# Turning attention probabilities with VectorE and SBUF transfers in place of TensorE transposes

## The diff under test

VectorE transposes the normalised probabilities in 32x32 pieces from SBUF to SBUF (`turn`), into the space of `xprob`. A turned piece stands on the partitions of its queries; SyncE moves each to the partitions of its keys with SBUF-to-SBUF transfers (`move`): for each group of eight heads, ten transfers of 32 partitions by 1 KB, the pieces on and under the diagonal. Those above stay zero from one memset. TensorE's transposes and their four PSUM uses go. `pv(u)` waits for its ten transfers; the exponentials of the cross attention that write `xprob` wait for them too. The order within the slot and the bank plan are changed, two copies move from VectorE to ScalarE, `x1` is dropped in favour of `x1c`. Besides, the first 7 blocks of rows get a buffer of their own (`xg_first`), loaded in the last slot of attention.

```diff
-        probT = sb("probT", [128, 4, 4, S])
+        probT = sb("probT", [128, 2, 4, 8, 32])
...
+        turned = [xprob[:, 2 * u:2 * u + 2].rearrange("p a g s -> p (a g s)").rearrange("p (i h q) -> p i h q", i=4, q=32)
+                  for u in range(2)]
...
+        MOVES = 16 * 10
+
         @block.sync
         def _(sp):
+            def move(s, b, u):
+                sp.wait_ge(turns, 4 * b + 2 * u + 2)
+                for ik in range(4):
+                    for iq in range(ik, 4):
+                        sp.dma_start(probT[32 * ik:32 * ik + 32, u, iq].rearrange("p h q -> p (h q)"),
+                                     turned[u][32 * iq:32 * iq + 32, ik].rearrange("p h q -> p (h q)")).then_inc(moved[u], 16)
...
+                    for u in range(2):
+                        move(s, k, u)
+                if isinstance(s, int) and s == B + 2:
+                    sp.wait_ge(scattered[0], 16 * 2 * plan.size[0])
+                    sp.dma_start(xg_first[:], placed[0][0:AHEAD * 128, :].rearrange("(n p) d -> p n d", p=128)).then_inc(first_loaded, 16)
...
+                if on(f):
+                    rope_add(f, 1)
                 if on(k):
                     norm_fill(k, 2)
                     norm_fill(k, 3)
                 if on(f):
                     rope_sin(s, 2)
-                    rope_add(f, 1)
...
-            def xexp_fill(s, b, n):
+            def xexp_fill(s, b, k, n):
                 name = f"a.S{n}"
+                wait(act, moved[n // 2], MOVES * (min(k + 1, B) if isinstance(k, int) else k + 1))
...
+            def turn(s, b, c, n):
+                u, r = divmod(n, 2)
+                dve.wait_ge(normed, 4 * b + n + 1)
+                if r == 0:
+                    wait(dve, moved[u], MOVES * b)
+                    wait(dve, ring.filled[ring.bank(f"k.OT{u}")], ring.count(s - 1, f"k.OT{u}"))
+                    if on(c):
+                        filled(dve, s, f"c.PT{2 * u + 1}")
+                nc.vector.transpose(turned[u][:, :, 4 * r:4 * r + 4, :], prob[:, n].rearrange("p h (i q) -> p i h q", q=32)).then_inc(turns, 1)
...
                 def pv(u):
-                    for r in range(2):
-                        drained(pe, s, f"k.PT{2 * u + r}")
+                    pe.wait_ge(moved[u], MOVES * (k + 1))
                     dst = free(f"k.OT{u}")
                     for j in range(4):
                         for r in range(2):
                             h = 2 * (4 * u + j) + r
                             last = nc.tensor.matmul(dst[64 * r:64 * r + 64, j * S:(j + 1) * S],
-                                                    v[q][:, h * DK:(h + 1) * DK], probT[:, 2 * u + r, j, :],
+                                                    v[q][:, h * DK:(h + 1) * DK], probT[:, u, :, 4 * r + j, :],
                                                     start=True, stop=True)
```

More of the change, by code:

```diff
@@ L29 @@
 SINKHORN_ITERS = 3
+AHEAD = 7
 class SlotRing:
@@ L98, in decoder_layer @@
         scattered = [sem(f"scattered{g}") for g in range(plan.groups)]
+        xg_first = keep("xg_first", [128, AHEAD, ROW])
+        first_loaded = sem("first_loaded")
         f_loaded = sem("f_loaded")
@@ L107, in decoder_layer @@
                         [(temp_sb[:], temp), (eidx_sb[:], eidx)], tri, ones, fw_hi, fw_lo, fwo_sb,
-                        f_loaded, fo_loaded, f_hi, f_lo, fwg, fwp, fwo, plan, routing, placed, cleared, scattered)
-        ffn_phase(nc, sem, ps, routing, plan, x2_all, fw_hi, fw_lo, fwo_sb, ident, mhalf, eps, f_lo, fo_loaded, placed, answered,
+                        f_loaded, fo_loaded, xg_first, first_loaded, f_hi, f_lo, fwg, fwp, fwo, plan, routing, placed, cleared, scattered)
+        ffn_phase(nc, sem, ps, routing, plan, x2_all, fw_hi, fw_lo, fwo_sb, ident, mhalf, eps, f_lo, fo_loaded, xg_first, first_loaded, placed, answered,
                   cleared, scattered, out)
@@ L114, in attention_phase @@
                     xcos, xsin, ident_d, causal_d, gsel_d, wqkv, wo, xwq, xwkv, xwo, rw, rb, also_loaded, tri, ones,
-                    fw_hi, fw_lo, fwo_sb, f_loaded, fo_loaded, f_hi, f_lo, fwg, fwp, fwo, plan, routing, placed, cleared, scattered):
+                    fw_hi, fw_lo, fwo_sb, f_loaded, fo_loaded, xg_first, first_loaded, f_hi, f_lo, fwg, fwp, fwo, plan, routing, placed, cleared, scattered):
     with ExitStack() as phase:
@@ L170, in attention_phase @@
         rstd1 = sb("rstd1", [128, 1])
-        x1 = sb("x1", [128, D])
         x1c = [sb(f"x1c{p}", [128, D]) for p in range(2)]
@@ L233, in attention_phase @@
         normed = sem("normed")
+        turns = sem("turns")
+        moved = [sem(f"moved{u}") for u in range(2)]
         st1_ready = sem("st1_ready")
@@ L344, in slot @@
                     sp.dma_start(cx[q][:], ctx[bass.ds(k, 1), :, :].rearrange("a s d -> s (a d)")).then_inc(cx_loaded[q], 16)
+                    if isinstance(s, int) and s == 1:
+                        sp.wait_ge(const_ready, 5)
+                    for u in range(2):
[3 more added lines that the diff above has]
+                    sp.dma_start(xg_first[:], placed[0][0:AHEAD * 128, :].rearrange("(n p) d -> p n d", p=128)).then_inc(first_loaded, 16)
             slots(sp, slot)
@@ L353, in _ @@
             nc.gpsimd.memset(xk_pad[:].bitcast(F32), 0.0)
+            nc.gpsimd.memset(probT[:], 0.0).then_inc(const_ready, 1)
             for p in range(2):
                 nc.gpsimd.memset(xv[p][:], 0.0).then_inc(const_ready, 1)
-            pool.wait_ge(const_ready, 2)
+            pool.wait_ge(const_ready, 3)
             for p in range(2):
@@ L509, in slot @@
                     cross_hi(a)
+                if on(c):
+                    copy(s, "c.OT", xoT[:].rearrange("p c s -> p (c s)"))
                 if on(f):
@@ L512, in slot @@
                     q_copy(s, 3)
-                if on(k):
-                    copy(s, "k.PT1", probT[:, 1].rearrange("p j s -> p (j s)"))
-                if on(f):
                     copy(s, "f.Q5", v[p][:, COLS:2 * COLS])
+                    copy(s, "f.T0", qT[p][:, 0:4, :].rearrange("p c s -> p (c s)"))
                 for stage_ in marked("act", s, "d"):
                     routing.act(act, 0, stage_)
[L519 to L522, removed]
                 if on(a):
@@ L525, in slot @@
                 if on(k):
-                    copy(s, "k.PT3", probT[:, 3].rearrange("p j s -> p (j s)"))
+                    copy(s, "k.OT0", oT[:, 0:4, :].rearrange("p c s -> p (c s)"))
                 if on(f):
-                    copy(s, "f.T0", qT[p][:, 0:4, :].rearrange("p c s -> p (c s)"))
-                if on(k):
-                    copy(s, "k.OT0", oT[:, 0:4, :].rearrange("p c s -> p (c s)"))
+                    copy(s, "f.T1", qT[p][:, 4:8, :].rearrange("p c s -> p (c s)"))
+                if on(c):
+                    copy(s, "c.T", xonT[:], n=S)
                 if on(a):
-                    xexp_fill(s, a, 0)
+                    xexp_fill(s, a, k, 0)
                 if on(k):
@@ L535, in slot @@
                 if on(a):
-                    xexp_fill(s, a, 1)
+                    xexp_fill(s, a, k, 1)
                 if on(f):
@@ L539, in slot @@
                 if on(a):
-                    xexp_fill(s, a, 2)
-                    xexp_fill(s, a, 3)
+                    xexp_fill(s, a, k, 2)
+                    xexp_fill(s, a, k, 3)
                 for n in splits(s):
@@ L570, in make_constants @@
                 dve.wait_ge(masks_made, 1)
-                dve.wait_ge(const_ready, 4)
+                dve.wait_ge(const_ready, 5)
                 routing.dve_open(dve)
@@ L604, in normalise @@
                 dve.wait_ge(rs_ready, b + 1)
-                for d in (dst, kept):
+                for d in (dst, kept) if kept is not None else (dst,):
                     last = nc.vector.tensor_scalar(d, y[:], mv[:, 0:1], rs[:, 0:1], ALU.subtract, ALU.mult)
@@ L677, in slot @@
                 if on(a):
-                    normalise(a, y1, mv1, rstd1, x1[:], x1c[p][:], rstd1_ready, x1_ready)
+                    normalise(a, y1, mv1, rstd1, x1c[p][:], None, rstd1_ready, x1_ready)
                 if on(k):
@@ L697, in slot @@
                     cross_rope(s, a, p)
+                if on(k):
+                    turn(s, k, c, 0)
+                    recip_fill(s, 2)
                 if on(f):
@@ L702, in slot @@
                 if on(k):
-                    recip_fill(s, 2)
-                if on(c):
-                    copy(s, "c.OT", xoT[:].rearrange("p c s -> p (c s)"))
+                    turn(s, k, c, 1)
+                    recip_fill(s, 3)
+                if on(a):
+                    cross_lo(a)
+                for stage_ in marked("dve", s, "d"):
+                    routing.dve(dve, 0, stage_)
                 if on(k):
-                    copy(s, "k.PT0", probT[:, 0].rearrange("p j s -> p (j s)"))
-                    recip_fill(s, 3)
+                    turn(s, k, c, 2)
+                    turn(s, k, c, 3)
```

(56 more changed lines are left out.)

## The computation

```python
scores = jnp.einsum('bhqd,bhkd->bhqk', Q, K)
causal = jnp.triu(jnp.ones((S, S), dtype=bool), k=1)
scores = jnp.where(causal, -jnp.inf, scores) / sqrt(DK)
attn = jax.nn.softmax(scores, axis=-1)
out = jnp.einsum('bhqk,bhkd->bhqd', attn, V)
```

## The kernel as it stood

| what | us |
|---|---|
| median of 3 runs (lowest to highest) | 980.22 (976.67 to 980.36) |
| the profiled execution, its span | 976.88, 975.1 |
| TensorE (PE) busy | 868.1 (89%) |
| VectorE (DVE) busy | 724.7 (74%) |
| ScalarE (ACT) busy | 702.2 (72%) |
| GpSimd (POOL) busy | 558.3 (57%) |

### One profiled run, no edit

How to read it: one execution, slowest core, us unless ns; L and a number is a source line. 1 busy time by engine, 2 the same in 40 slices (tenths; PEclk the granted TensorE clock), 3 DMA queues, 4 the chain that set the end, 5 groups by cost and what they waited for, 6 DMA issues and landing times. The chain is left out here.

```text
span 975.1 us, 23052 instructions
## 1 busy us (share of the span) xinstructions
PE 868.1 (89%) x6662; PEld 675.8 (69%) x6694; DVE 724.7 (74%) x2124; ACT 702.2 (72%) x2471; POOL 558.3 (57%) x846
## 2 busy tenths in 40 slices
PE   4999999999999999999999887799998669998970
PEld 3677777777777777777777775577776446776760
DVE  3678888888888888888888888888887446754773
ACT  3788888887888888888888885678887235454553
POOL 5665555555555555555555555588886114577760
PEclk9999999999999999999999999899999579998995
DMA  4990000000000000000000000000000051114334
GB/s 130 259 105 10 10 8 8 8 8 11 8 8 8 13 8 8 8 8 8 8 13 9 9 9 7 15 26 26 24 26 26 12 139 36 37 54 139 118 116 121
DMA packets 63299, 39.17 MB, mean 40 GB/s; under 512 B 15904, under 2 KB 60192, under 8 KB 63232
## 3 DMA queue, kind: packets, MB, share of 16 engines
q1 hardware_dynamic: 58688, 28.89, 12.8%
q0 software_dynamic: 4544, 9.45, 2.9%
HBM read 21.51 MB, written 16.81 MB: 39 GB/s over the span
## 5 line engine op out<-in xcount | busy, mean ns | idle before, releaser
L458 ACT ACTIVATE prob<-ps,negmax 128x128 f32<-128x128 f32 x512 | 181.8, 413 | 8.9 <-DVE negmax L577 8.9
L378 POOL TENSOR_TENSOR prob<-prob,recip 128x512 f32<-128x512 f32 x128 | 137.1, 1080 | 41.9 <-DVE recip L582 41.8
L466 ACT ACTIVATE xprob<-ps,xmax 128x128 f32<-128x128 f32 x512 | 145.2, 423 | 21.4 <-DVE xmax L577 21.4
L387 POOL TENSOR_TENSOR qk_sin<-qk,sin_sb 128x128 f32<-128x128 f32 x256 | 115.7, 472 | 57.2 <-ACT qk L445 56.9
L458 ACT ACTIVATION_READ_ACCUMULATOR prob<-ps,negmax 128x1 f32 x512 | 129.9, 254 | 0.0
L1489 POOL DMA_INDIRECT answered<-ysb,goes_to x78 | 77.1, 988 | 62.5 <-DVE ysb L1580 47.7
L577 DVE TENSOR_REDUCE xmax<-ps 128x4 f32<-128x512 f32 x128 | 87.2, 689 | 32.9 <-PE ps L866 32.5
L445 ACT ACTIVATE qk<-ps 128x512 f32<-128x512 f32 x128 | 74.1, 605 | 48.8 <-PE ps L783 48.8
L393 POOL TENSOR_TENSOR qk<-qk_cos,qk_sin 128x256 f32<-128x256 f32 x128 | 94.7, 741 | 19.6 <-DVE qk_cos L586 19.6
L402 POOL TENSOR_TENSOR ve<-mv,eps 128x1 f32<-128x1 f32 x64 | 12.2, 191 | 158.3 <-DVE mv L600 157.9
L781 PE MATMUL ps<-w_lo,xT_hi 128*128 128x512 f32 x192 | 92.0, 479 | 7.4 <-DVE xT_lo L611 7.4
(11 more groups left out here) (205 smaller groups left out, 2240.0 us busy)
## 6 DMA issues: line engine op xcount, KB each, us to landing
xg<-placed SPq DMA_DIRECT2D x8, 528.0 KB, 7.4
yq<-answered SPq DMA_DIRECT2D x8, 512.0 KB
placed<-blank_x SPq DMA_DIRECT2D x1, 3008.0 KB, 24.3
xf<-in_x SPq DMA_DIRECT2D x32, 64.0 KB, 1.8
xres<-in_x SPq DMA_DIRECT2D x32, 64.0 KB
cx<-in_ctx SPq DMA_DIRECT2D x32, 64.0 KB, 1.7
out_y<-yo SPq DMA_DIRECT2D x8, 256.0 KB, 2.4
placed<-blank_x SPq DMA_DIRECT2D x1, 1984.0 KB, 21.3
```

Of the source, the lines that this page charges most:

```text
L378: nc.gpsimd.tensor_tensor(prob[:, n], prob[:, n], recip[:, n, :, None].broadcast_to([128, 4, S]), ALU.mult).then_inc(normed, 1)
L387: last = nc.gpsimd.tensor_tensor(sines[:, :, side, :], part[:, :, 1 - side, :], table, ALU.mult)
L458: last = nc.scalar.activation(prob[:, n, j, :], bank(name)[:, j * S:(j + 1) * S], ACT.Exp, bias=negmax[:, n, j:j + 1], accum_out=sums[:, n ...
L466: last = nc.scalar.activation(xprob[:, n, g, :], bank(name)[:, g * S:(g + 1) * S], ACT.Exp, bias=xmax[:, n, g:g + 1])
```

## A guess before measuring

The prediction took TensorE to bound the kernel where the change acts, but a longer path to the second product to lengthen slots: 980 + 59 - 5 = 1034 us, put at 1028 for slack in slots with routing, range 970 to 1080.

## Measured

Change in run time: +40.3%.

The kernel became slower: 1373.22 us (1371.12 to 1382.85, 10 runs) against 979.82 us (976.67 to 982.17, 10 runs), a ratio of 1.4034, 95% interval 1.4003 to 1.4064. That is +393 us.

What follows compares the result with a forecast made beforehand.

Steps and rivals of the forecast that it cites:

- The direction: Whole kernel: slower, chance 0.73; faster 0.2, within half a per cent 0.07.
- the queue: Ahead of the second product, SyncE issues ten transfers in turn, 0.38 us each, from 411.2 to 415.0 us.
- TensorE's saved transposes: In each attention slot, 2.4 us leaves TensorE, alone worth about 75 us; the longer path makes slots 1.9 us longer instead.
- everything behind the second product would take no longer than before: TensorE's 4.5 us from the second product of probabilities and values to the router follows in order, then the next slot.
- VectorE was to stay nearly level: In each slot, VectorE trades three 512-wide copies for four turns of like size.
- Turn and landing: On the path to the second product: 0.7 us for a turn, 1.8 us from a transfer's issue to landing.
- The early loading of rows: At the start of the expert phase, removes TensorE's 6.41 us wait for rows, of which about 5 are won.
- The case for a faster kernel: Attention slots: 32-row transfers issue in about 0.1 us, normalisations come earlier; slot about 20.8 us, kernel near 930; faster, chance 0.2.

## Looking back

### Why the prediction was wrong

The direction was right, the size was not: 1028 us with a range of 970 to 1080 were forecast, 1373.22 us measured, +48 forecast against +393.

The main cause of the outcome is the queue of issues on SyncE. The change puts 20 transfers per slot, issued one after another, between VectorE's turns and TensorE's second product of probabilities and values; each takes 0.63 us, 12.6 us per slot, on a path that runs from slot to slot. With the same bytes in 8 transfers the kernel took 1170.04 us; with an eighth of the bytes in 20 transfers, 1373.61 us, no different; with 20 transfers of another shape, which like the 8 stay within their partitions, 1378.78 us.

Taken apart one after the other, the 393 us are 75 for one product of the cross attention that the change had moved behind the wait (1298.17 us with it put back alone), 243 for the queue (1055.19 us with two transfers per slot in place of 20 besides, nine pieces of ten not moved), and 75 that stay.

Point by point:

- That TensorE's saved transposes would not pay, because the path through the turns and transfers to the second product sets the slot: held. TensorE fell from 98% busy in a stretch of attention to 63%.
- The term that was mis-sized is the queue. The prediction took an issue at 0.33 us, from one load out of DRAM issued by itself, estimated 0.38 with a gap, and charged ten of them, "if the first ten issues still occupy SyncE, it is 0.6 us worse". Measured: 0.591 us an issue, 0.63 with the gap, and all 20 in one unbroken queue. In the slot of the kernel before that the forecast was worked out on, the second normalisation ended at 407.3 (the row below) and a turn takes 0.7, so the first two turns would end at 408.0; 12.6 us of queue and 1.3 us of landing then put the second product at 421.9 in place of 414.92, an estimate of 7.0 us later per slot where 1.9 was said. Over 31 slots that is 217 us in place of 59.
- The step that failed outright is that everything behind the second product would take no longer than before. The change had also moved the cross attention's output product (`xout`) behind it. VectorE, whose order is fixed, stood 9.2 us per slot before the residual that needs this product, and held back score maxima with which ScalarE's exponentials begin; TensorE waited 1.7 us for a rotary addition that GpSimd had behind the same layer norm. From the second product to the weight load of the router's it was 8.75 us; before the change, 4.20. This 4.55 us and the 7.0 us of the queue make the 11.6 us by which the slot grew, from 22.5 to 34.1; some of the 4.55 is the lower clock (below). With that product put back ahead alone, the kernel took 1298.17 us, 75 less; together with 8 transfers 1069.61 us.
- Not seen at all: a wait that occurs once. In the fourth slot SyncE issues the blanking of the DRAM rows, ahead of that slot's transfers: from 81.94 to 121.24 us it issued these and the loads behind them. TensorE stood 28.05 us, where it stood 3.74 us in an ordinary slot. Before the change nothing that TensorE soon needed stood behind it: it was busy 38.2 us of the 40 in which the blanking was issued.
- Not seen either: the granted clock. In a stretch of 170 us of attention it fell from 1.00 to a mean of 0.80, between the levels of 2.4 and 1.2 GHz. Behind an idle time of 3.74 us, sixteen matmuls of the product took 1.97 us, against 1.09 us at the full clock. With 8 transfers and the product put back, the gaps were short and the clock was 0.99. By the windows from 400 to 570 us TensorE was busy 24.9 us per slot, against 21.3 with two transfers and the product put back, where its work is the same in another order and the clock is 1.00: an estimate of 3.6 us per slot more work at the lower clock. How much of it lies on the path that sets the slot was not separated.
- VectorE was to stay nearly level; it was busy 775.1 us where it had been 724.7. It had room for that, since it stood 9.2 us in the slot.
- Turn and landing were right: 0.69 us a turn where 0.7 was taken, 1.8 us from issue to landing. The early loading of rows brought 3.9 us where 5 were taken.
- The case for a faster kernel, issues of 0.1 us each, is refuted: even an issue with no other just ahead of it took 0.51 us.

The row of the kernel before from which the first two turns are dated above:

```profile
406.08 1.22 POOL L378 TENSOR_TENSOR prob<-prob,recip 128x512 f32<-128x512 f32 x1
```

What is left when the queue is cut to two transfers and the product is put back, 1055.19 us, is still 75 us above the kernel before. By its trace it is that single wait (27.3 us there) and a slot of 24.2 us against 22.5, in which TensorE, 88% busy, waits for the other engines, longest (1.39 us) for VectorE's `xq_pad`. So even a cheap queue would not have let the saved transposes pay in this order of the slot.

The Trainium skill, "DMA: Bandwidth & Descriptors", section "Rules for kernel authors", says to gather many small transfers into one large one, as under 64 KB one pays mostly overhead. The runs agree: 32 KB and 4 KB transfers gave the same time, and 8 transfers in place of 20 took 203 us off.

### What to carry to other kernels

Price a move between partitions by the number of transfers times the issue time of the engine that issues them, as measured back to back for that kind of transfer, and ask what else that engine has in its fixed order ahead of them. Where a new wait is put into one engine's order, follow what stands behind it on that engine and which engine is held by that: here one product behind the wait held VectorE for 9 us per slot. A busy share of 98% says what removed work could bring only as long as nothing longer takes its place on the path from slot to slot.

### What the runs showed of the hardware

An SBUF-to-SBUF issue on SyncE held the queue equally long for 4 KB, for 32 KB and for one to four pieces of 32 KB in one transfer: medians of 0.591, 0.591 and 0.594 us back to back, and 0.601 for 32 KB over 128 partitions. With no other just ahead of it, it held the queue 0.51 us. Loads from DRAM in the same slots held it 0.33 to 0.42 us. Why the one is dearer than the other was not tried, nor were the issues shared out over two engines.

VectorE's two small operations that make `xq_pad` and `xk_pad` took medians of 0.64 and 0.45 us before and 1.12 and 1.02 us after, where they fall under GpSimd's normalisation of two groups of heads. In VectorE's order they stand ahead of the last two turns. With 20 transfers the queue hides the 1.06 us that they take longer; with two, TensorE waits 1.39 us for `xq_pad`. The Trainium skill, "SBUF — State Buffer", section "Who interferes with whom", says that a VectorE instruction with two SBUF inputs and a GpSimd instruction that reads SBUF contend, and that the one that comes second waits. The trace agrees with that in kind; no run here took the two apart.
